# First layer's weights loaded in seven blocks later in the first quarter; gathers of the later quarters placed at other jobs

**Profiler page.** One profiled execution on the slowest core, in us unless ns is written; L12 is line 12 of the kernel. 1 busy time (PEld: TensorE's weight loads), 2 busy tenths in 40 slices (PEclk: granted clock), 3 DMA queues, 4 the chain that ended last, 5 costly groups with the idle time before them and its releaser, 6 DMA issues.

```text
span 1271.8 us, 15044 instructions
## 1 busy us (share of the span) xinstructions
PE 1215.7 (96%) x6016; PEld 427.9 (34%) x6016; DVE 934.5 (73%) x840; ACT 84.6 (7%) x137; POOL 758.4 (60%) x767
## 2 busy tenths in 40 slices
PE   1579999999999999999999999999999999999999
PEld 0233333333333333333333333333333333333333
DVE  0357788888855688899874678898884568899970
ACT  0000000000110000000010000000010000000001
POOL 6777766677643567777753357777763355774420
PEclk9889999999999999999999999999999999999999
DMA  3243369998954879998975579999995477998840
GB/s 85 72 154 84 90 150 209 221 205 193 214 130 102 176 174 212 218 208 189 220 181 123 127 151 213 212 209 205 199 211 124 109 175 167 214 198 202 188 106 0
DMA packets 74684, 210.56 MB, mean 166 GB/s; under 512 B 20020, under 2 KB 20404, under 8 KB 60536
## 3 DMA queue, kind: packets, MB, share of 16 engines
q0 software_dynamic: 36176, 135.31, 54.6%
q1 hardware_dynamic: 38304, 74.15, 18.3%
q10 hardware_dynamic: 136, 0.14, 0.0%
HBM read 76.35 MB, written 0.01 MB: 60 GB/s over the span
## 4 chain that ended last, share of the span: by engine, by line
PE 85%; POOL 6%; DMA 4%; issue 2%; DVE 2%; SPq 0%; ACT 0%; DVEq 0%; POOLq 0%
PE u L551 49%; PE z_ps L577 19%; PE x_ps L588 6%; POOL nat L391 6%; PE x_ps L530 3%; PE u L546 3%; DMA w_sb<-in_w_chunks 2%; PE u L588 2%; DVE prod L507 2%; PE x_ps L594 2%; DMA prod<-prod 1%; PE u L553 1%; DMA nat<-in_tbl,ids_sb 1%; PE u L645 1%; PE x_ps L600 0%
## 5 line engine op out<-in xcount | busy, mean ns | idle before, releaser
L507 DVE TENSOR_TENSOR prod<-u,emb_t 128x1024 f32<-128x1024 f32 x720 | 834.6, 1217 | 223.0 <-PE u L553 216.3
L551 PE MATMUL u<-q_sb,w_sb 64*128 64x512 f32 x1520 | 736.8, 614 | 9.9 <-ACT q_sb L428 6.9
L553 PE MATMUL u<-q_sb,w_sb 64*128 64x512 f32 x1520 | 737.4, 614 | 0.0
L391 POOL DMA_INDIRECT nat<-in_tbl,ids_sb x640 | 619.7, 968 | 197.1 <-issue 193.7
L551 PEld LDWEIGHTS u<-q_sb,w_sb 64*128 64x128 f32 x1520 | 261.6, 188 | 422.8 <-issue 253.4
L577 PE MATMUL z_ps<-prod,four 128*32 128x512 f32 x1952 | 272.1, 600 | 2.6 <-DVE prod L518 1.5
L553 PEld LDWEIGHTS u<-q_sb,w_sb 64*128 64x128 f32 x1520 | 261.4, 188 | 0.0
L408 POOL DMA_DIRECT2D prod<-prod x109 | 105.9, 972 | 243.3 <-DVE prod L507 224.1
L577 PEld LDWEIGHTS z_ps<-prod,four 128*32 128x32 f32 x1952 | 52.7, 108 | 171.4 <-issue 101.6
L530 PE MATMUL x_ps<-ident,nat 128*128 128x128 f32 x320 | 54.8, 296 | 41.4 <-DMA nat<-in_tbl,ids_sb 41.4
L428 ACT ACTIVATE q_sb<-x_ps 128x512 f32<-128x512 f32 x80 | 47.9, 598 | 637.5 <-PE x_ps L530 615.2
(11 more groups left out here) (24 smaller groups left out, 136.7 us busy)
## 6 DMA issues: line engine op xcount, KB each, us to landing
prod<-prod POOLq DMA_DIRECT2D x109, 1024.0 KB, 8.3
w_sb<-in_w_chunks SPq DMA_DIRECT2D x160, 320.0 KB
emb_t<-q_sb SPq DMA_DIRECT2D x288, 64.0 KB
nat<-in_tbl,ids_sb POOLq DMA_INDIRECT x640
w_sb<-in_w SPq DMA_DIRECT2D x1, 1792.0 KB, 7.8
w_sb<-in_w SPq DMA_DIRECT2D x1, 512.0 KB, 8.1
ids_sb<-in_ids SPq DMA_DIRECT2D x1, 240.0 KB, 4.8
z_t<-in_dense_t ACTq DMA_DIRECT2D x4, 32.0 KB, 1.9
```

The source lines that it names most:

```text
L391: nc.gpsimd.indirect_dma_start(out=nat[:, g % NAT_SLOTS, b, f, :], out_offset=None, in_=tables[2 * p + f], in_offset=bass.IndirectOffsetOn ...
L507: nc.vector.tensor_tensor(prod[:, slot, :, :], u[:, j % U_SLOTS, :, :], emb_t[:, g, half:half + 1, :].to_broadcast([P, 2, QB]), ALU.mult). ...
L551: nc.tensor.matmul(u[:, j % U_SLOTS, 0, :], w[0:E, :], q_sb[0:E, q_slot(t, p), :], start=True, stop=True)
L553: nc.tensor.matmul(u[:, j % U_SLOTS, 1, :], w[E:P, :], q_sb[E:P, q_slot(t, p), :], start=True, stop=True).then_inc(u_ready, 1)
```

**Starting point.**

- median of 3 runs: 1274.32 us (1274.27 to 1275.43)
- the profiled execution: its own time, its span: 1273.62 us, 1271.8 us
- TensorE / VectorE / GpSimd / ScalarE busy: 1215.7 / 934.5 / 758.4 / 84.6 us
- chain that ended last: PE 85%, POOL 6%, DMA 4%, issue 2%, DVE 2%
- TensorE's waits by releaser: gathers 41.4 us in 7 (all before 90 us), pair copies 6.9 in 9, job weights 2.7 in 3, VectorE 1.5, folds 1.1
- issue of the first layer's weights by SP: at 82.14 us, 1792 KB in one transfer, landing after 7.8 us
- busy share of the DMA engines in 225 to 250 us: 0.97, at 213 GB/s

**Computes.**

```python
def reference(dense_ctx, ids, tbl_0, ..., tbl_39, W_top1, b_top1, W_top2, b_top2, W_top3, L0_rec_param):
    e = jnp.stack([tbl_0[ids[:, 0]], ..., tbl_39[ids[:, 39]]], axis=1)      # (2048, 40, 64)
    p, q = e[:, rowidx], e[:, colidx]                                      # the 780 pairs
    z = jnp.einsum('bie,fie,bif->bi', p, L0_rec_param, q)                  # (2048, 780)
    h = jnp.concatenate([z, dense_ctx], axis=1)
    h = jnp.maximum(h @ W_top1 + b_top1, 0.0)                              # (796, 512)
    h = jnp.maximum(h @ W_top2 + b_top2, 0.0)                              # (512, 256)
    return h @ W_top3                                                      # (256, 1)
```

**Patch.** The load of the first layer's weights, one transfer at job 18 (`START[3]`), becomes seven transfers of one block each (256 KB) at jobs 110, 114, ..., 134; the four small loads behind it move to job 138. For the later quarters the gathers of a pair, which started every 10 jobs from job 200 t - 84, start every 11.5 jobs from 200 t - 95 (pairs 0 to 6), every 8 jobs from 200 t - 13 (pairs 7 to 15), and every 11.5 jobs from 200 t + 60 (pairs 16 to 19). The gathers of the first quarter stay where they were.

```diff
+W1_POSITION = 110
@@ def gather_position(t, p, n):
     if t == 0:
         return 0 if p < 2 * NAT_SLOTS else START[6] - 16 + 8 * (p - 2 * NAT_SLOTS) + n
-    return t * JOBS - 84 + 10 * p + 10 * n // 8 + (1 if p == NAT_SLOTS else 0)
+
+    if p < NAT_SLOTS:
+        return t * JOBS - 95 + (23 * p + 23 * n // 8) // 2
+    if p < 16:
+        return t * JOBS - 13 + 8 * (p - NAT_SLOTS) + n
+    return t * JOBS + 60 + (23 * (p - 16) + 23 * n // 8) // 2
@@ def _(sp):
-                if j == START[3]:
-                    sp.dma_start(w1_sb[:], w1).then_inc(mlp_weights_loaded, DMA)
+
+                if W1_POSITION <= j < W1_POSITION + 4 * KT and (j - W1_POSITION) % 4 == 0:
+                    k = (j - W1_POSITION) // 4
+                    sp.dma_start(w1_sb[:, k, :], w1[:, k, :]).then_inc(mlp_weights_loaded, DMA)
+                if j == W1_POSITION + 4 * KT:
                     sp.dma_start(w2_sb[:], w2).then_inc(mlp_weights_loaded, DMA)
@@ def _(act):
-                        act.wait_ge(mlp_weights_loaded, 5 * DMA)
+                        act.wait_ge(mlp_weights_loaded, (KT + 4) * DMA)
@@ def _(pe):
-                        pe.wait_ge(mlp_weights_loaded, 5 * DMA)
+                        pe.wait_ge(mlp_weights_loaded, (KT + 4) * DMA)
```

**Outcome.** The kernel needs nearly the same time, 0.28% more.

The change made the kernel slower: 1279.55 us, the median of 13 runs (1274.51 to 1283.10), against 1274.66 us (1273.43 to 1278.00); ratio 1.0028, 95% interval 1.0018 to 1.0038 (the two medians by themselves give 1.0038). In a second group of runs, beside the first four experiments, it took 1280.81 us (4 runs, 1278.25 to 1282.28) against 1275.12 us (25 runs), ratio 1.0046 (1.0029 to 1.0063). The executions spread over 8.6 us where those of before spread over 4.6 us, and the profiled one, at 1275.57 us, is among the fastest: its trace shows a part of the loss only. A second trace of the same kernel, of an execution of 1278.25 us, stands under the experiments.

The account below looks back on a forecast made before the run. Behind 100 us TensorE is busy nearly all the time, so only its remaining gaps move the end. 1274.3 + 1.4 (front) - 1.9 (later quarters) = 1273.8 us, range 1270.5 to 1276.8.

Parts of the forecast that it names:

- The step that failed: Seven blocks moving while DMA engines are 0.97 busy: nothing added, since weights are fetched ten jobs ahead and sums lag 13.
- The front: First gap, pairs 7 and 11: TensorE gains 5.5 us, then only 0.38 is won and the clock costs 1.8: +1.4 us.
- pair 7's wait of 3.67 us: At 86 us: the wait closes with the weights gone, and the lower clock behind it, about 1.8 us, goes too.
- idle 5.1 us at pair 11: TensorE arrives at 119.6 us and waits for gathers until 124.75 us; the clock falls again, costing 1.8 us.
- The later quarters: Second gap: 2.7 us of waits for job weights and 1.1 us for a fold; about half goes, -1.9 us.
- The fold's 1.1 us: Wait for a fold in the later quarters, part of the waits of which about half was counted on to go.
- The waits for job weights there: Later quarters: 2.7 us of waits, part of the second term, of which about half was counted on to go.
- The rival that came true: Gathers and blocks delay folds and job weights, a microsecond or so per quarter, second-term waits stay: 1278.7 us; slower chance 0.13.

Follow-up runs that it names:

- the first four experiments: Blocks alone 1277.13 us; gathers alone 1273.43 us; the change with blocks at job 50 1275.30 us; the change unedited 1280.81 us; kernel before 1275.12 us.

**Why the prediction of no change was wrong.**

The main cause of the measured outcome: the seven blocks of the first layer's weights now move from job 110, where the DMA engines were already 0.97 busy before, and in the same jobs as the gathers of the second quarter, which the change starts at job 105 instead of 116. There the weights of the jobs come late and TensorE, which has no other gap at that place, waits. With the blocks at job 50 and all else as changed the kernel took 1275.30 us (ten runs, 1274.38 to 1276.21); with them at job 110, in the same group of runs, 1280.81 us (four runs, 1278.25 to 1282.28): 5.5 us of the 5.7 us that the change lost there against the kernel before (1275.12 us). In steps: the new places of the gathers alone took 1273.43 us (-1.7), the load in blocks at job 50 beside them brings it to 1275.30 us (+1.9), and the blocks at job 110 to 1280.81 us (+5.5).

- **The step that failed** is the one that added nothing for the blocks in the full stretch, on the ground that weights are fetched ten jobs or more ahead and sums lag 13 jobs. The slack was taken from job distances, and it was not asked how long the load waits for its issue. What the traces show is 2.9 us of slack for the load at fault (needed 108.2 us behind a fixed sum, issued at 95.15 and landing after 10.15), and a load that is issued 3.9 to 4.1 us later than that. The term was sized 0 and measured 5.5 us.
- **How the load comes late.** SP issues everything in the order of the program: four spreading transfers, a block, the job weights. With the blocks at job 50 the four took 2.41 us to issue, SP then had time to spare, and the load itself took 0.33 us to issue. With the blocks at job 110 the four took 4.84 and 5.15 us in the two traces, a block 1.8 us more, and the load 1.49 and 1.65 us. Loads of an eighth of a block at the same jobs, also issued by SP, cost nothing (1275.24 us with them, 1275.26 us before), so the number of issues is not enough: the bytes are needed. The bytes alone are not enough either. With the blocks issued by ScalarE the median was 1276.50 us, though three of ten executions took 1279.89 to 1283.28 us; and with the blocks at job 110 but the gathers of before the DMA engines were as busy (1.03 from 225 to 250 us, as with the change), and the traced execution had no wait there. How much of the loss is SP's time on the blocks and how much the full engines stays open. So does the part of the four loads behind the blocks, which go with them to job 78 when the blocks go to job 50: they are issued from 250.07 us, behind the late load, so they do not delay its issue, but no run moved their 0.5 MB alone.
- **It takes both halves.** The blocks alone took 1277.13 us (+2.0) and the gathers alone 1273.43 us (-1.7) against 1275.12 us; their sum is +0.3 us, and together they cost +5.7 us. The stage in question, from the end of the first quarter's front to the first layer of the next quarter, took 206.96 us before, 206.96 with the blocks alone and 206.97 with the gathers alone, and 208.10 and 210.78 with both.
- **Why the loss differs from run to run.** One load that misses by 1.0 us costs 1.1 us; one that misses by 2.27 us costs 3.8 us, because four jobs behind it run at half the clock (granted clock 0.83 from 255 to 265 us, against 1.00). The Trainium skill, page "TensorE: Matmul & The Clock Gate", section "HAM oscillation — how this bites in real kernels", describes waits for a DMA after which the next matmuls start at the lower clock. The trace agrees in that the clock falls behind such a wait (jobs 0.85 us apart in place of 0.43), and differs in that three jobs behind the wait still ran at the upper clock and then four at the lower. The two traces of the change are of executions of 1275.57 and 1278.25 us, both below the medians of 1279.55 and 1280.81 us. What the slower executions lose beyond that was not traced, only that moving the blocks takes it away.
- **The front was right in its course.** The forecast was that pair 7's wait of 3.67 us and the low clock behind it would go, and that TensorE would then idle 5.1 us at pair 11, whose gathers GpSimd issues no earlier, and lose its clock there, +1.4 us in all. Pair 7's transposes started at 84.97 us without a wait, pair 11's at 124.68 us after 5.25 us of idleness, and the granted clock was 0.71 in the stretch from 125 to 130 us. The size fits the medians: taking the load from job 18 to job 50, with the new gathers, cost 1.9 us (1273.43 to 1275.30 us). Single traces do not show it. The front was 1.0 and 1.3 us longer in the two traces of the change and 2.4 to 3.4 us in the other kernels with the blocks away from job 18, but also 2.0 us longer with the gathers alone, where its program had not changed. There pair 7 waited 0.40 us in place of 3.67: the load was issued 0.39 us behind pair 7's last gather, and in the profiled execution of before 0.19 us ahead of it. The prediction took a wait for a part of the kernel that was there in one execution, and how often it comes is not known.
- **The later quarters came out by size, and only half by mechanism.** Of 3.8 us of waits half was to go, -1.9 us, and the gathers alone gained 1.7 us by the medians. The fold's 1.1 us went in every trace with the new gathers (the last stage fell from 317.04 to between 315.83 and 316.12 us), and stayed with the old ones (317.01). The waits for job weights there did not shrink: 2.7 us before, 3.2 us with the gathers alone, 3.7 us in the change's first trace, 3.1 us with the blocks at job 50. Where the rest of the gain comes from is not shown.
- **The rival that came true** is the one that was named as the strongest way to slower, blocks and gathers that delay job weights past their slack, at 1278.7 us. The mechanism was named rightly; that the price lies near the 1279.55 us measured is luck. It had been put as a microsecond or so in each quarter, with the fold's wait staying; what the traces show sits in the first quarter, with that wait gone.

**What to carry to other kernels.**

A large load that is moved out of one wait's way must be given a place by what the DMA engines and the issuing queue have free there, not by the job where it is needed: at job 50, with the engines 0.3 busy before, the same blocks delayed no job weights of the first quarter; at job 110, with 0.97, they made the kernel 5.5 us slower than that. Slack in jobs is not slack in time: count from the issue of the load, and look at how long the queue ahead of it takes to issue. Closing a wait ahead of a producer with a fixed pace (GpSimd's gathers, 1.25 us each) moves the wait to the next place where the consumer catches up. And a wait that is read from one trace need not be in the median execution: here 0.6 us in the time of one issue went with 3.67 or 0.40 us of waiting.

**What the runs showed of the hardware that was not expected.**

- How long SP needs to issue the same transfer differs widely, and the busy share of the DMA engines alone does not tell it. The 320 KB load took 0.33 us at 228.62 us in the change, with a busy share of 1.06 from 225 to 235 us, and 1.49 us at 245.91 us, right behind a block; with the blocks at job 50 it took 0.33 us at 243.45 us, with 1.03 from 235 to 245 us. Four 64 KB transfers took 2.41 us there and up to 6.07 us in other kernels. Small transfers suffer too: one of 32 KB took 1.47 us. In the eight traces every issue of SP that took more than 1 us began within 1 us of the end of the one before it; what sets its length is not shown.
- Another issuing engine is no other way to memory: with the blocks on ScalarE's queue SP's four transfers still took 6.07 us to issue, and the median fold landed after 9.7 us, against 8.8 us with the gathers alone and 8.7 and 9.1 us in the two traces of the change. The Trainium skill, page "DMA: Bandwidth & Descriptors", section "Issuing engines are not separate DMA queues", says that transfers of all issuing engines run on the same 16 DMA engines, and the trace fits that; it adds that the time of starting one is usually small beside the transfer itself. Here one start was small too (1.65 us beside a landing of 11.22 us), but together they were all that SP had: between 238.09 and 246.43 us in the change's second trace it did nothing but issue (1.30 + 5.15 + 1.77 of 8.34 us).
- After waits of TensorE of 2.27 us (the change's second trace) and 1.88 us (the blocks at job 110 with the old gathers) about four jobs ran at the lower clock, with a granted clock of 0.83 in the 10 us around them. After waits of 0.99 and 1.63 us (the change's first trace) and 1.82 us (the blocks issued by ScalarE) none did, at a granted clock of 1.00. What decides between them is not shown.
